# A four-layer graph network on one core: biases as bf16 parts, positions on two engines, records in fourteen parts

### What does this kernel compute?

```python
x = LN(x + segment_sum(edge_weight[:, None] * x[dst], src) @ W.T + b)          # layer 0 (bias b)
q, k, v = (x @ Wq.T) / SCALING, x @ Wk.T, x @ Wv.T                              # layer 1: attention over edges
a = softmax over the edges of one dst of (k[src] . q[dst] per head + edge_attr)
x = LN(x + segment_sum(v[src] * a, dst) @ Wo.T)
red = segment_sum(x[src] + relvectors[edge_type], dst)                          # layer 2: a GRU cell
x = LN(x + gru_cell(red, x, w_ih, w_hh, b_ih, b_hh))                            # gi = red @ w_ih.T + b_ih, gh = x @ w_hh.T + b_hh
h = relu(gcn_conv(x, W1, b1)); h = relu(gcn_conv(h, W2, b2))                    # layer 3
x = LN(x + (h @ fc1_w + fc1_b) @ fc2_w + fc2_b)
```

### Which lines change?

Three things are changed, in six engine queues.

**Biases.** brow and pick are no longer tensors of their own but lie in oh and ohT, which are free until the send stage; DVE clears brow first, so ACT's loads of the biases wait for v_set. After the counts DVE splits brow into three bf16 parts whose sum is the float32 value (bf16 of the value, of the rest, and of the rest of that) and copies pick to bf16; SP moves the parts with six DMAs into bsplit and bpick, 12 rows each. Each bias product is then one bf16 product with 12 rows. A fifth block of bpick has a one for both b_ih and b_hh.

**Positions.** DVE keeps the comparison and the scan; the product and the addition of each block are on POOL. The mask and the running sum have two buffers each, so DVE may be a block ahead. POOL's first scatter comes behind these 50 instructions.

**Records.** CH is 32: fourteen parts of 32 tiles.

The order stays; the operands of the bias products are other tensors. The diff:

```diff
--- before.py
+++ after.py
@@ -26,7 +26,7 @@
 GT = 5
 GW = GT * P
 GH = GW // 2
-CH = 64
+CH = 32
 CUT = 3 * P
 SLOTS = 4
 NA = 6
@@ -188,9 +188,13 @@
 
         BP = {"ih": 0, "hh": 1, "b0": 2, "fc2": 2, "fc1": 2, "b1": 2, "b2": 3}
         assert 2 * D + DF + D1 == 3 * D
-        brow = sb("brow", [4, 3 * D])
-        pick = sb("pick", [4, 4 * P])
         bcols = sb("bcols", [P, 3])
+        bsplit = sb("bsplit", [12, 3 * D], BF16)
+        bpick = sb("bpick", [12, 5 * P], BF16)
+        bpart = Q[0:4, 0:3 * (3 * D) // 2].bitcast(BF16).rearrange("p (k n) -> p k n", k=3)
+        brest = Q[0:4, 2048:2048 + 3 * D]
+        bcast = Q[0:4, 4096:4096 + 5 * P // 2].bitcast(BF16)
+        assert NWT * D >= 4096 + 5 * P // 2
         wnat = Q[:, 0:NWT * D].rearrange("p (r n) -> p r n", n=D)
         G = sb("G", [P, GR, D + NREL])
         Gf = G[:, :, :].rearrange("p r n -> p (r n)")
@@ -201,6 +205,8 @@
         assert 2 * BH == EC + 1 and BH * (NB + NG) <= 2 * (GR - 1) * (D + NREL)
         oh = sb("oh", [P, U, P])
         ohT = sb("ohT", [P, 4, P])
+        brow = oh[:, :, :].rearrange("p r n -> p (r n)")[0:4, 0:3 * D]
+        pick = ohT[:, :, :].rearrange("p r n -> p (r n)")[0:4, :]
         WW = D + H + NREL
         workf = sb("work", [P, 4 * WW])
         work = workf[:, :].rearrange("p (s n) -> p s n", s=4)
@@ -313,6 +319,9 @@
         run_to = rest[:, 0:EC + 1]
         in_it = rest[:, EC + 1:2 * (EC + 1)].bitcast(I32)
         ones_t = rest[:, 2 * (EC + 1):3 * (EC + 1)]
+        mask2 = [junk, G[:, 1:3, :].rearrange("p r n -> p (r n)")[:, 0:EC + 1]]
+        run2 = [run_to, G[:, 3:5, :].rearrange("p r n -> p (r n)")[:, 0:EC + 1]]
+        mult = G[:, 5:7, :].rearrange("p r n -> p (r n)")[:, 0:EC + 1]
 
         PSA = ctx.enter_context(nc.psum_tensor("PSA", [P, 8 * 512], F32))
         PS = [PSA[:, 512 * i:512 * (i + 1)] for i in range(8)]
@@ -424,6 +433,14 @@
                                pattern=[[1, P]], channel_multiplier=-1).then_inc(consts, 1)
 
 
+            for b in range(NB):
+                pool.wait_ge(s_("pos_r"), b + 1)
+                if b > 0:
+                    pool.wait_ge(s_("pos_a"), b)
+                pool.tensor_tensor(mult, run2[b % 2], mask2[b % 2], ALU.mult).then_inc(s_("pos_m"), 1)
+                pool.wait_ge(s_("pos_m"), b + 1)
+                pool.tensor_tensor(pos, pos, mult, ALU.add).then_inc(s_("pos_a"), 1)
+
             for t in range(T):
                 if t % CH == 0:
                     pool.wait_ge(s_("places"), t // CH + 1)
@@ -497,6 +514,10 @@
                          ).then_inc(ld_e, 16)
             sp.dma_start(in_att[0:EREST, EC * H:(EC + 1) * H], edge_attr[EC * P:E, :]).then_inc(ld_e, 16)
 
+            sp.wait_ge(s_("b_split"), 1)
+            for k in range(3):
+                sp.dma_start(bsplit[4 * k:4 * k + 4, :], bpart[:, k, :]).then_inc(s_("b_bias"), 16)
+                sp.dma_start(bpick[4 * k:4 * k + 4, :], bcast).then_inc(s_("b_bias"), 16)
             sp.wait_ge(recs_done, 2)
             sp.dma_start(tab_rec[0:EC * P, :].rearrange("(p t) c -> p t c", t=EC), recs[:, 0:EC, :]
                          ).then_inc(rec_out, 16)
@@ -576,6 +597,7 @@
             act.dma_start(FC1[:, :], fc1_w).then_inc(ld_w, 16)
             act.dma_start(FC2[:, :], fc2_w).then_inc(ld_w, 16)
             act.dma_start(REL[:, :], rel).then_inc(ld_w, 16)
+            act.wait_ge(v_set, 1)
             for n, b in (("b0", b0), ("ih", b_ih), ("hh", b_hh), ("fc1", fc1_b), ("fc2", fc2_b), ("b1", b1), ("b2", b2)):
                 act.dma_start(brow[BP[n]:BP[n] + 1, BO[n]:BO[n] + b.shape[0]], rows(b, b.shape[0])).then_inc(ld_w, 16)
 
@@ -802,7 +824,8 @@
             def bias(ps, name, n, off=0):
 
                 k = BP[name]
-                pe.matmul(ps, pick[0:k + 1, k * P:(k + 1) * P], brow[0:k + 1, BO[name] + off:BO[name] + off + n], start=True, stop=False)
+                pe.matmul(ps, bpick[:, k * P:(k + 1) * P], bsplit[:, BO[name] + off:BO[name] + off + n],
+                          start=True, stop=False)
 
             def times(ps, aT, name, off, n, start, stop=True):
                 c0 = WCOL[name] + off
@@ -887,6 +910,7 @@
                 pe.matmul(PS[4 + c][0:1, 0:T2H], bcol[0:NK, 1:2], S[0:NK, c * T2H:(c + 1) * T2H], start=True, stop=True)
             pe.matmul(PS[6][0:1, 0:NK], bcol[0:NK, 2:3], ident[0:NK, 0:NK], start=True, stop=True).then_inc(s_("b_pe"), 1)
 
+            pe.wait_ge(s_("b_bias"), 96)
             def n1_turn_sums(b, r, turn):
                 pe.wait_ge(s_("n1_a"), b + 1)
                 wait_old(pe, s_("n1_aTc"), b)
@@ -1058,7 +1082,7 @@
                 rz, nn = PS[(3, 6)[r]], PS[(4, 7)[r]]
                 at, xt = RT[:, :, b * P:(b + 1) * P], (XT, AT)[r]
 
-                pe.matmul(rz[:, 0:2 * D], ones[0:2, :], brow[0:2, 0:2 * D], start=True, stop=False)
+                pe.matmul(rz[:, 0:2 * D], bpick[:, 4 * P:5 * P], bsplit[:, 0:2 * D], start=True, stop=False)
                 times(rz[:, 0:2 * D], at, "ih", 0, 2 * D, False, stop=False)
                 times(rz[:, 0:2 * D], xt, "hh", 0, 2 * D, False)
                 bias(nn[:, 0:D], "ih", D, 2 * D)
@@ -1135,6 +1159,7 @@
             link(dve.memset(padr[:, R_DST:R_DST + 1].bitcast(F32), float(NOEDGE)))
             link(dve.memset(epsb[:, :], EPS))
             link(dve.memset(dT[:, :], -1.0))
+            link(dve.memset(brow[:, :], 0.0))
             dve.memset(X[:, (NB - 1) * D:NB * D], 0.0).then_inc(v_set, 1)
             dve.wait_ge(ld_e, 160)
 
@@ -1153,6 +1178,15 @@
                     link(dve.tensor_scalar(junk, tile_of, float(b), None, ALU.is_equal, ALU.add,
                                            accum_out=cntn[k][:, b:b + 1]))
                 dve.sem_inc(s_("v_cnt"), 1)
+            dve.wait_ge(wt_t, NWT)
+            link(dve.tensor_copy(bpart[:, 0, :], brow[:, :]))
+            link(dve.tensor_tensor(brest, brow[:, :], bpart[:, 0, :], ALU.subtract))
+            link(dve.tensor_copy(bpart[:, 1, :], brest))
+            link(dve.tensor_tensor(brest, brest, bpart[:, 1, :], ALU.subtract))
+            link(dve.tensor_copy(bpart[:, 2, :], brest))
+            link(dve.tensor_copy(bcast[:, 0:4 * P], pick[:, :]))
+            link(dve.tensor_tensor(bcast[:, 4 * P:5 * P], pick[:, 0:P], pick[:, P:2 * P], ALU.add))
+            dve.sem_inc(s_("b_split"), 1)
             link(dve.memset(G[:, 0, :], float(NOEDGE)))
             dve.sem_inc(s_("pad_m"), 1)
             for k in range(2):
@@ -1187,10 +1221,13 @@
             link(dve.memset(ones_t, 1.0))
             link(dve.memset(pos, 0.0))
             for b in range(NB):
-                link(dve.tensor_scalar(junk, tile_of, float(b), None, ALU.is_equal))
-                link(dve.tensor_tensor_scan(run_to, ones_t, junk, place[:, b:b + 1], ALU.mult, ALU.add))
-                link(dve.tensor_tensor(run_to, run_to, junk, ALU.mult))
-                link(dve.tensor_tensor(pos, pos, run_to, ALU.add))
+                if b > 1:
+                    dve.wait_ge(s_("pos_m"), b - 1)
+                dve.tensor_scalar(mask2[b % 2], tile_of, float(b), None, ALU.is_equal).then_inc(s_("pos_e"), 1)
+                dve.wait_ge(s_("pos_e"), b + 1)
+                dve.tensor_tensor_scan(run2[b % 2], ones_t, mask2[b % 2], place[:, b:b + 1], ALU.mult, ALU.add
+                                       ).then_inc(s_("pos_r"), 1)
+            dve.wait_ge(s_("pos_a"), NB)
             dve.tensor_copy(recs[:, :, R_POS], pos).then_inc(recs_done, 1)
 
             link(dve.tensor_scalar(bcol[:, 0:NG], iota_f[:, 0:NG], float(GW), None, ALU.mult))
```

### What does the profiler show before the change?

One profiled execution on the slowest core, in us unless ns is written; L12 is line 12 of the kernel. 1 busy time (PEld: TensorE's weight loads), 2 busy tenths in 40 slices (PEclk: granted clock), 3 DMA queues, 4 the chain that ended last, 5 costly groups with the idle time before them and its releaser, 6 DMA issues.

```text
span 3785.9 us, 53836 instructions
## 1 busy us (share of the span) xinstructions
PE 2916.1 (77%) x10862; PEld 1831.7 (48%) x10863; DVE 2178.6 (58%) x7167; ACT 680.5 (18%) x1768; POOL 1629.3 (43%) x1961
## 2 busy tenths in 40 slices
PE   2157777757778777777688877877777999999998
PEld 1133434435546444444476766642333666455754
DVE  5856666634443588888788888767775000543002
ACT  0012222200013222222100000015552000452000
POOL 0057777754320477777577777500000222001443
PEclk6578898889999888888677677657788999999999
DMA  2034322247641344443433333403332444003887
GB/s 95 33 77 112 108 101 101 101 129 199 192 125 44 84 106 107 107 106 106 74 99 103 102 103 104 77 2 124 126 126 88 146 139 142 1 1 106 276 268 231
DMA packets 317488, 423.25 MB, mean 112 GB/s; under 512 B 182634, under 2 KB 227888, under 8 KB 317014
## 3 DMA queue, kind: packets, MB, share of 16 engines
q0 software_dynamic: 105264, 324.88, 28.8%
q1 hardware_dynamic: 208024, 92.58, 9.4%
q10 hardware_dynamic: 3982, 3.24, 0.3%
HBM read 312.03 MB, written 112.79 MB: 112 GB/s over the span
## 4 chain that ended last, share of the span: by engine, by line
PE 43%; DVE 17%; DMA 13%; POOL 12%; issue 11%; ACT 2%; SPq 1%; DVEq 1%; POOLq 0%; ACTq 0%
PE PSA L846 14%; POOL G L450 7%; PE PSA L810 7%; DMA tab_m<-G,posi 6%; PE PSA L969 5%; PE PSA L833 5%; POOL tab_m L432 4%; DMA G<-tab_k,srci 4%; DVE S L1524 3%; PE PSA L1024 2%; DMA G<-tab_v,srci 2%; DVE S L1525 1%; DMA G<-tab_m 1%; PE PSA L923 1%; PE PSA L805 1%
## 5 line engine op out<-in xcount | busy, mean ns | idle before, releaser
L468 POOL DMA_DIRECT2D G<-tab_A x375 | 201.4, 538 | 1110.3 <-PE PSA L846 644.8
L432 POOL DMA_INDIRECT tab_m<-G,posi x448 | 436.4, 974 | 353.3 <-DVE G L1268 267.3
L450 POOL DMA_INDIRECT G<-tab_k,srci x448 | 426.2, 951 | 306.0 <-DMA tab_v<-KV 169.8
L450 POOL DMA_INDIRECT G<-tab_v,srci x448 | 439.7, 981 | 165.3 <-issue 96.6
L864 PE MATMUL PSA<-ident,oh 128*128 128x128 f32 x896 | 309.1, 345 | 232.2 <-DVE oh L1237 228.5
L969 PE MATMUL PSA<-work,oh 128*128 128x256 f32 x896 | 418.2, 560 | 46.9 <-DVE work L1452 32.0
L602 ACT COPY ohT<-PSA 128x128 f32<-128x128 f32 x896 | 237.5, 265 | 1062.6 <-PE PSA L864 1039.6
L1237 DVE TENSOR_SCALAR oh<-iota_f,dstl 128x128 f32<-128x128 f32 x1344 | 413.9, 309 | 5.5 <-DVE near L1373 0.5
L873 PE MATMUL PSA<-X,ohT 128*128 x896 | 349.4, 481 | 43.7 <-DVE G L1266 22.6
L923 PE MATMUL PSA<-Q,ohT 128*128 x896 | 365.6, 500 | 15.8 <-ACT ohT L602 8.0
L864 PEld LDWEIGHTS PSA<-ident,oh 128*128 128x128 f32 x896 | 143.8, 160 | 471.8 <-DVE oh L1237 448.0
(11 more groups left out here) (315 smaller groups left out, 4118.5 us busy)
## 6 DMA issues: line engine op xcount, KB each, us to landing
G<-tab_A POOLq DMA_DIRECT2D x375, 320.0 KB
tab_A<-G SPq DMA_DIRECT2D x125, 320.0 KB, 2.1
G<-tab_m SPq DMA_DIRECT2D x224, 129.0 KB, 2.6
G<-tab_m POOLq DMA_DIRECT2D x224, 129.0 KB
WT<-tab_m SPq DMA_DIRECT2D x544, 1.0 KB
rec<-tab_rec SPq DMA_DIRECT2D x448, 6.5 KB
tab_m<-G,posi POOLq DMA_INDIRECT x448
G<-tab_k,srci POOLq DMA_INDIRECT x448
```

Source lines behind the costliest of these rows:

```text
L432: pool.indirect_dma_start(tab_m[0:E, :], bass.IndirectOffsetOnAxis(ap=posi[:, t:t + 1], axis=0), G[:, t % GR, :MW], None, bounds_check=E - ...
L450: pool.indirect_dma_start(G[:, t % GR, :p.w], None, p.table, bass.IndirectOffsetOnAxis(ap=srci[:, t:t + 1], axis=0)).then_inc(p.rows[t % G ...
```

### How long did it take before?

| | |
|---|---|
| runs of the kernel, median (lowest to highest) | 3793.4 us (3788.97 to 3793.51), 3 runs |
| the profiled execution | 3787.5 us, its span 3785.9 us |
| busy, PE / DVE / POOL / ACT | 2916.1 / 2178.6 / 1629.3 / 680.5 us |
| mean granted TensorE clock | 0.836 of full speed |

### What did the forecast say?

No engine alone was taken to bound the kernel (PE 43%; DVE, DMA and POOL 42%). 3787.5 - 19.1 + 5.5 + 15.9 - 8.7 - 16.4 = 3764.7 us for the profiled execution, forecast 3767, range 3724 to 3788.

### What happened to the run time?

Change in run time: -1.0%.

The changed kernel takes **3750.4 us** (median of 4 runs, 3746.43 to 3755.23) beside 3793.45 us for the kernel before on the same chip: a ratio of **0.9897** (95% interval 0.9882 to 0.9912), so 33 to 45 us less. In a second set of runs it was 3747.4 beside 3785.9 us, ratio 0.9900 (0.9885 to 0.9915). The forecast was 3767 with a range of 3724 to 3788: the sign and this range held, the forecast's own range of 3752 to 3780 did not, and the gain was 16.6 us larger than forecast. The profiled execution took 3748.93 us, its span 3747.1.

The account below looks back on a forecast made before the run.

Parts of the forecast that it names:

- Records, -19.1 forecast: Records stage: DVE's wait before the first places ends with the 32nd load instead of the 64th, 19.1 us sooner.
- The rival that the parts arrive no sooner: Records stage: the first 32 loads land with the next 32, so no gain there; 3786 us, chance 0.05.
- Split in front: Before the positions loop: DVE's seven instructions splitting the biases are covered by nothing and add 5.5 us (4.5 to 5.8).
- Positions, +15.9 forecast: Positions loop: DVE's and POOL's four instructions take turns, 3.42 us a turn, 85.5 us for 25, so +15.9 us.
- n1, -8.3 forecast: n1: the bf16 bias product takes 0.30 instead of 0.63 us, saving 0.33 a block in full; 25 blocks, -8.3 us.
- n3, -14.9 forecast: n3: blocks go from 8.94 to 8.32 us, sigmoid to sigmoid, 24 times 0.62, so -14.9 us.
- the ring: n3: ACT and DVE's chain from sigmoid through PE's turn of the rows to the next sigmoid bounds blocks at 8.32 us.
- the first rival: Positions loop: DVE and POOL do not block each other, POOL bounds it, -16.6 instead of +15.9; 3735 us, chance 0.27.
- a cheap POOL price: Positions loop: POOL's instructions cost 0.49 us, a second input being free; 2.44 us a turn, 61 us, -9.
- bias products that give PE nothing: n1 and n3: every change of type costs what the bf16 passes save, lengths stay; 3792 us, chance 0.08.
- dear POOL instructions: Positions loop: POOL's instructions take 1.5 us each, turn 4.46, loop 111 us; 3793 us, chance 0.04.
- The lower clock in n3: n3: PE's rests drop its granted clock from 0.97 to 0.50, PE bounds the block; +172, 3939 us, chance 0.04.

Follow-up runs that it names:

- the runs with the late split: Two versions of the changed kernel: bias split right before places(0), n3's copies reordered, positions loop without blocking; 3706.3 us and 3698.2 us.
- the run with the rows first: Changed kernel with ACT's n3 copy of the turned rows behind the next block's gates, ahead of the copy of turned inputs; 3728.9 us, ratio 0.9856.
- the run without biases: Changed kernel without the three bias products of n3; 3748.6 us, ratio 0.9907 to the kernel before.

### Why was the prediction right, and where it was not?

- **Records, -19.1 forecast, -19.1 measured.** The step "the part is complete 1.92 us after the issue of its last load" carried over from the 64th to the 32nd load, which was followed by DVE's start after 1.73 us (202.87 to 204.60); the run with parts of 32 alone shows that it needs nothing else of the change. The rival that the parts arrive no sooner is out.
- **Split in front, +5.5 forecast, +5.0 measured.** As said: nothing covers it there; the seven instructions take 4.4 us, casts 0.55 where I had 0.70 and differences 0.95 where I had 1.09. (The loop's second memset starts at 96.0 to 97.4 us in the nine traces with the split in front, at 92.2 and 92.9 in the two without it, so a pair of traces gives this cost to about 1 us.) That cover was to be had 100 us later in the same queue, the runs with the late split show.
- **Positions, +15.9 forecast, +4.8 measured: the step that failed in size.** That the two engines take turns was right, against the rival without blocking; and POOL's price, taken at 0.98 us from a bound, is 1.06. What failed is the sum itself. I put the four durations one after the other, as if each were exclusive from its first to its last moment: by the measured prices 0.38 + 1.08 + 2 x 1.06 = 3.58 us. The turn is 2.94: at each of four handovers 0.10 to 0.21 us overlap, 0.16 in the mean. The rows show it directly: the scan ends 0.88 us after the product before it, not 1.08, and the addition 0.85 us after the scan, not 1.06. I had even allowed a cost for handing over and no gain. In the earlier trace rows the overlap could be seen: the 8-column instruction, 0.17 us alone, ended 0.02 us after POOL's cast, not 0.17. The gather of the earlier trace rows was a weaker witness than I took it for: the next scan (1861.72, 1.05 us) lies beside the rest of the same gather without being stretched. The Trainium skill (SBUF — State Buffer, Who interferes with whom) says that the other engine is blocked for a whole instruction; here the measurement decides, and what is exclusive in this loop is 0.10 to 0.21 us shorter than an instruction.
- **n1, -8.3 forecast, -8.0 measured, and the nearness is part luck** (n1 took 123.5 to 126.4 us in the eleven profiled runs with these biases, 133.8 and 136.2 without). The bias product steps 0.21 us where I had 0.30: the change of weights around it shrank too, which I had left at 0.19. PE's saving counts in full, as said: each later block is 0.41 us shorter, which would make some 10 us. But the fourth of ACT's distances between blocks, 5.80 us before, is 7.61 here, at the end of a stretch at the lower clock (0.50 from 1101 to 1114 us); in four of the other traces it is 5.39, and n1 takes 123.5 or 123.6 us.
- **n3, -14.9 forecast from the first to the last sigmoid, -15.6 measured.** 8.27 us a block (three of 24 at 8.61 or 8.62) against 8.32 forecast, and leg by leg as forecast: 5.61 us from the sigmoid to PE's turn of the rows, 2.66 from there to the next sigmoid. The first block, from PE's first turn to the first sigmoid, fell from 14.4 to 12.9 us, the 1.5 of the forecast. PE's own saving was larger than assumed (the 512 columns step 0.31 us instead of some 0.46), and that made no difference, as a ring without PE implies. That the ring bounds was shown by the run with the rows first, and by the blocks at full clock in the run without biases.
- **Keys, values and n2, 0 forecast, -5.9 measured.** It is the values stage: 532.0 us from the first to the last exponential before, 526.1 after. In the eleven other profiled runs, all with the same code there, it took 524.0 to 529.9, one of them (528.7) the kernel before with nothing but smaller parts. The profiled execution of before is the longest of thirteen, so I take no mechanism from it; why it varies was not settled.
- **The sum.** Of the 15.8 us between the forecast for the profiled execution (3764.7) and its 3748.9, 11.1 are the positions and 5.9 keys, values and n2; the others, between -1.1 and +2.7 us each, make up +1.1 together. So the sign rests on terms that came out as worked out, and 3750.4 lies 1.6 us below the forecast's own range. The wide range held because its lower part was there for the first rival and for a cheap POOL price, and neither came: luck, as far as the size goes.
- **The rivals.** Engines that do not block each other, bias products that give PE nothing, parts that come no sooner, dear POOL instructions: all out, by the steps above. The lower clock in n3 did not come with the change (0.96), but the run without biases shows that it was a fair rival: there the clock fell to 0.50 again and again (0.92 in the mean of the stage), with PE busy 164.31 of 208 us, and the mean block got longer. It cost 7.6 us from the first to the last sigmoid beside the changed kernel, far less than the rival's +172 us, since the clock came back each time.

### What carries over to other kernels?

Before work is moved to a second engine, ask which instructions of the two meet at a shared path, and let the second engine work beside those that don't: here two instructions on GpSimd cost 4.8 us and one, beside a scan with an input in PSUM, gained 14.5. Where an engine gets shorter in a ring, look for the wait that remains: the gain beyond it comes only when the queue that closes the ring is re-ordered, and re-ordering can close another ring through the same buffer. And work that stands on the path may have a hiding place in the same queue, at the next long wait.

### What did the runs show of the hardware?

- A bf16 bias product of 12 rows between float32 products steps 0.21 us for 256 columns and 0.31 for 512, against 0.63 and 1.05 (3324.97 to 3326.02 us before) for the float32 products of 3 and 2 rows. That is more than the columns' share: by the 0.14 us of 320 columns in the earlier trace rows, an estimate, 0.10 us of the 0.21 lie around the change of weights, against 0.19 of the 0.63.
- GpSimd's two-input instruction on 416 float32 columns takes 1.06 us alone, dearer than VectorE's 0.59. The Trainium skill's rate (GPSIMD Engine Reference, Performance versus the Vector engine) gives an estimate of 0.90.
- In this loop a VectorE instruction and GpSimd's two-input ones held each other up where it had two SBUF inputs (the scan, 1.82 us instead of 1.08) or was the comparison in its short form (up to 1.17 instead of 0.38). The scan with one input in PSUM (1.08) and the comparison in the slower accumulating form (0.59) both ran beside GpSimd at the durations they have alone.
- In n3 without the bias products PE's granted clock fell from 1.00 to 0.50 after eight of fourteen rests of 2.00 to 2.35 us and stayed at 1.00 after the other six; four products of 512 columns then took 3.04 us instead of 1.88. With rests of 0.67 to 1.03 us it stayed at 1.00 in the changed kernel.
